# A decoder layer on eight cores: decay chain ahead of and between the first two weight chunks, constants made on GpSimd, two rotation adds on VectorE

**Profiler page.** The page is one execution under the profiler, slowest core; times in us unless marked ns, Lnnn a source line. Parts: engine busy times, 40 slices in busy tenths (PEclk is TensorE's granted clock), DMA queues, the critical chain, the costliest instruction groups (busy, mean ns, idle before and its releaser), DMA issues.

```text
span 296.6 us, 4254 instructions; the slowest of 8 cores (294.0 to 296.6 us)
## 1 busy us (share of the span) xinstructions
PE 280.9 (95%) x1403; PEld 223.0 (75%) x1411; DVE 271.4 (91%) x414; ACT 237.5 (80%) x446; POOL 51.9 (17%) x44
## 2 busy tenths in 40 slices
PE   6778899999999999999899999999999998989996
PEld 2456677777777878777688888888888876768885
DVE  2489799999999999998999989989999998999992
ACT  3389699779779788995999998987987786867840
POOL 1041016415235145050002101101101000000000
PEclk9979799999999999999999999999999999999999
DMA  6999999999969888989889999999987963899101
GB/s 156 275 352 338 348 328 345 333 341 323 325 233 283 257 299 281 284 302 296 313 233 303 335 344 336 350 348 317 305 291 272 301 225 133 276 296 323 66 0 35
DMA packets 13414, 82.30 MB, mean 277 GB/s; under 512 B 1744, under 2 KB 2256, under 8 KB 3920
## 3 DMA queue, kind: packets, MB, share of 16 engines
q1 hardware_dynamic: 13392, 82.03, 83.9%
HBM read 81.76 MB, written 0.26 MB: 277 GB/s over the span
## 4 chain that ended last, share of the span: by engine, by line
PE 61%; DVE 27%; DMA 4%; issue 3%; ACT 3%; SPq 1%; DVEq 0%; ACTq 0%
DVE w_low L593 17%; PE ps_proj L120 11%; PE ps_proj L122 11%; PE ps_proj L121 10%; PE ps_out L120 5%; PE ps_out L121 5%; PE ps_out L122 5%; PE ps_turn L1069 4%; DMA raw<-in_v 4%; PE ps_score L1169 2%; PE ps_y L1180 2%; PE ps_y L1129 2%; ACT w_high L316 2%; PE ps_side L1069 1%; PE ps_score L1119 1%
## 5 line engine op out<-in xcount | busy, mean ns | idle before, releaser
L593 DVE TENSOR_TENSOR w_low<-raw,w_high 128x1024 fp32r<-128x1024 f32 x150 | 191.0, 1316 | 8.3 <-ACT w_high L316 8.1
L316 ACT ACTIVATE w_high<-raw 128x1024 fp32r<-128x1024 f32 x150 | 149.6, 1062 | 10.8 <-DMA raw<-in_k 3.6
L120 PE MATMUL ps_proj<-w_high,xt_high 128*128 128x512 f32 x152 | 67.1, 441 | 5.6 <-DVE w_low L593 3.3
L122 PE MATMUL ps_proj<-w_high,xt_low 128*128 128x512 f32 x152 | 61.3, 403 | 0.0
L121 PE MATMUL ps_proj<-w_low,xt_high 128*128 128x512 f32 x152 | 61.3, 403 | 0.0
L120 PEld LDWEIGHTS ps_proj<-w_high,xt_high 128*128 128x128 f32 x152 | 29.6, 195 | 16.0 <-DVE w_low L593 6.3
L122 PEld LDWEIGHTS ps_proj<-w_high,xt_low 128*128 128x128 f32 x152 | 29.7, 195 | 6.9
L121 PEld LDWEIGHTS ps_proj<-w_low,xt_high 128*128 128x128 f32 x152 | 29.7, 195 | 6.8 <-issue 1.7
L120 PE MATMUL ps_out<-w_high,left_high 128*128 128x512 f32 x76 | 32.3, 425 | 1.3 <-DVE left_low L753 0.9
L121 PE MATMUL ps_out<-w_low,left_high 128*128 128x512 f32 x76 | 30.1, 395 | 0.0
L122 PE MATMUL ps_out<-w_high,left_low 128*128 128x512 f32 x76 | 30.0, 395 | 0.0
(11 more groups left out here) (196 smaller groups left out, 412.4 us busy)
## 6 DMA issues: line engine op xcount, KB each, us to landing
raw<-in_gu SPq DMA_DIRECT2D x10, 1024.0 KB, 5.7
raw<-in_q SPq DMA_DIRECT2D x8, 1024.0 KB, 14.7
raw<-in_gate SPq DMA_DIRECT2D x8, 1024.0 KB, 13.7
raw<-in_o SPq DMA_DIRECT2D x8, 1024.0 KB, 8.2
raw<-in_xk SPq DMA_DIRECT2D x8, 1024.0 KB, 6.5
raw<-in_xv SPq DMA_DIRECT2D x8, 1024.0 KB, 7.2
raw<-in_xq SPq DMA_DIRECT2D x8, 1024.0 KB, 8.3
raw<-in_xo SPq DMA_DIRECT2D x8, 1024.0 KB, 7.4
```

The source lines that it names most:

```text
L120: pe.matmul(out, lh, rh, start=first, stop=False)
L122: return pe.matmul(out, ll, rh, start=False, stop=last)
L316: act.activation(w_high[:, c % SPLIT, half(h), :], raw[:, c % RAW, half(h), :], ACT.Copy).then_inc(act_high, 1)
L593: dve.tensor_tensor(w_low[:, c % SPLIT, half(h), :], raw[:, c % RAW, half(h), :], w_high[:, c % SPLIT, half(h), :].bitcast(F32), ALU.subtr ...
```

**Starting point.**

| what | value |
|---|---|
| median time, 3 runs | 298.07 us |
| time of the profiled execution | 298.39 us |
| span of its slowest core (core 6) | 296.6 us |
| spans of the eight cores | 294.0 to 296.6 us |
| busy share: TensorE, VectorE, ScalarE, GpSimd | 95%, 91%, 80%, 17% |
| slowest chain, share of the span | PE 61%, DVE 27%, DMA 4%, issue 3%, ACT 3% |
| 16 to 24 us: TensorE, VectorE, ScalarE busy; granted clock; DMA | 6.39, 7.80, 6.92 us of 8; 0.79; 348 GB/s |
| 24 to 32 us: the same | 5.95, 7.90, 7.59 us of 8; 0.93; 341 GB/s |
| 32 to 40 us: the same | 7.93, 6.30, 5.38 us of 8; 0.86; 341 GB/s |
| low part of one half chunk on VectorE, mean of 150 | 1.316 us |
| the product with the cosines on VectorE, 128 x 512 (timeline) | 0.68 us |
| softplus inputs, three VectorE operations in a row | from 19.54 to 21.03 us |
| loads of ScalarE function tables after 10 us | at 16.51, 21.30, 30.10 us, 1.28 us each |
| landing of the first k half, issued at 1.65 us | ScalarE starts on it at 6.77 us |

**Task.**

```python
q = (hidden_states @ Wq.T).reshape(B, L, H, D)       # H=32, D=128, HID=512
k = (hidden_states @ Wk.T).reshape(B, L, KVH, D)     # KVH=8
v = (hidden_states @ Wv.T).reshape(B, L, KVH, D)
q = _apply_rope(q, cos, sin); k = _apply_rope(k, cos, sin)   # x*cos + rot(x)*sin, cos and sin = two equal halves
dt = jax.nn.softplus(hidden_states @ Win.T + dt_bias)
A = -jnp.exp(A_log_bias)
g = dt * A
G = jnp.cumsum(g, axis=-1)                            # over the 128 tokens
decay = jnp.where(causal, jnp.exp(G[..., :, None] - G[..., None, :]), 0.0)
y_intra = jnp.einsum('bhnij,bhnjd->bhnid', scores * decay, xc)   # scores = q k^T, xc = v * dt
```

**Change tried.** The Win weights are loaded second and the rates third, ahead of the first key chunk. Identity, triangle and causal mask are made on GpSimd from zeros. The small product with Win and the softplus are placed ahead of chunk k0's split and products, the cumulated sums between k0, v0 and q0. ScalarE loads the table of Exp after v0's copy. VectorE adds the two rotated parts of k0 and q0, GpSimd those of the others. The cosines are stored as one half. The warming matmuls are eight and two before, six and four after, the four now behind the Win product. Keys are turned after gate0 instead of after q0, and the decay logs of group 0 come before k1's products.

```diff
     @block.sync
         sp.dma_start(x_res[:, :], d["x"]).then_inc(ld_x, 16)
-        sp.dma_start(ident[:, :], d["ident"]).then_inc(ld_ident, 16)
+        sp.dma_start(win_raw[:, :, :], d["win"]).then_inc(ld_win, 16)
+        sp.dma_start(rates[:, :], d["rates"]).then_inc(ld_rates, 16)
...
     @block.scalar
+        def load_exp():
+            act.activation(warm, eps[:, :], ACT.Exp).then_inc(act_warm, 1)
...
         load_sqrt()
         deviations(0)
-        high(0, (0,))
-        turn_tokens(0)
-        high(0, (1,))
         act.wait_ge(ld_win, 16)
         act.activation(win[:, :, 0, :], win_raw[:, :, :], ACT.Copy).then_inc(act_win, 1)
+        turn_tokens(0)
+        act.wait_ge(ld_rates, 16)
+        act.activation(minus_a[:, :], a_log, ACT.Exp).then_inc(act_dt, 1)
+        act.wait_ge(dve_softplus, 1)
+        act.activation(dt_e[:, :], dt_e[:, :], ACT.Exp).then_inc(act_dt, 1)
+        high(0)
+        act.wait_ge(act_dt, 2)
+        act.activation(dt_e[:, :], dt_e[:, :], ACT.Ln, bias=1.0).then_inc(act_dt, 1)
+        act.wait_ge(dve_softplus, 3)
+        act.activation(ln_dt[:, :], ln_dt[:, :], ACT.Ln).then_inc(act_dt, 1)
         position = 0
         high_due(position)
-        act.wait_ge(ld_const, 16)
-        act.activation(minus_a[:, :], col("A_log"), ACT.Exp).then_inc(act_dt, 1)
         high_due(position + 1)
-        act.wait_ge(dve_softplus, 1)
-        act.activation(dt_e[:, :], dt_e[:, :], ACT.Exp).then_inc(act_dt, 1)
-        act.wait_ge(act_dt, 2)
-        act.activation(dt_e[:, :], dt_e[:, :], ACT.Ln, bias=1.0).then_inc(act_dt, 1)
...
             if g == 0:
                 high_due(position)
-                act.wait_ge(dve_softplus, 3)
-                act.activation(ln_dt[:, :], ln_dt[:, :], ACT.Ln).then_inc(act_dt, 1)
-            if g in (0, 2):
-                store_v(g // 2)
-                store_k_turned(g // 2)
+                store_v(0)
+                load_exp()
+            if g == 2:
+                store_v(1)
+                store_k_turned(1)
...
-            if g >= 1:
-                exp_decay(g)
+            if g == 0:
+                store_k_turned(0)
+            exp_decay(g)
             gate_tanh(g)
             store_q_turned(g)
             high_due(position + 2)
-            if g == 0:
-                exp_decay(0)
...
     @block.vector
         normalise(0)
-        low(0, 0)
-        low_tokens(0)
-        low(0, 1)
         dve.wait_ge(act_win, 1)
         dve.tensor_tensor(win[:, :, 1, :], win_raw[:, :, :], win[:, :, 0, :].bitcast(F32), ALU.subtract).then_inc(dve_win, 1)
-        position = 0
-        low_due(position)
-        dve.wait_ge(ld_const, 16)
-        rope("k", 0)
+        low_tokens(0)
+        dve.wait_ge(ld_rates, 16)
         dve.wait_ge(pe_dt, 1)
...
-        low_due(position + 1)
+        low(0)
         dve.wait_ge(act_dt, 3)
...
+        position = 0
+        low_due(position)
+        cumulate()
+        low_due(position + 1)
+        dve.wait_ge(ld_const, 16)
+        rope("k", 0)
+        dve.wait_ge(pe_pieces, 1)
+        dve.tensor_copy(cum3[:, :], ps_y[0:3 * NH, 0:P]).then_inc(cum_ready, 1)
...
             rope("q", g)
-            if g == 0:
-                cumulate()
...
             turned.then_inc(dve_rope, 1)
+            if (kind, g) in ADDED_BY_DVE:
+                dve.wait_ge(dve_rope, rotated(kind, g))
+                dve.tensor_tensor(straight, straight, crossed, ALU.add).then_inc(rope_added, 1)
...
     @block.gpsimd
         pool.memset(zeros[:, :], 0.0).then_inc(pool_const, 1)
+        pool.wait_ge(pool_const, 1)
+        pool.affine_select(ident[:, :], zeros[:, 0:P], pattern=[[1, P]], compare_op=ALU.not_equal, fill=1.0,
+                           channel_multiplier=-1).then_inc(pool_const, 1)
...
+        pool.affine_select(upto[:, :], zeros[:, 0:P], pattern=[[-1, P]], compare_op=ALU.is_gt, fill=1.0,
+                           channel_multiplier=1).then_inc(pool_const, 1)
+        pool.affine_select(causal[:, :, :], zeros[:, :].rearrange("p (h s) -> p h s", h=HPG), pattern=[[0, HPG], [1, P]],
+                           compare_op=ALU.is_ge, fill=NEG, channel_multiplier=-1).then_inc(pool_const, 1)
...
-        add_rope("k", 0)
         for g in range(NG):
-            add_rope("q", g)
+            if ("q", g) not in ADDED_BY_DVE:
+                add_rope("q", g)
...
     @block.tensor
-        stay_warm(8)
-        pe.wait_ge(ld_ident, 16)
+        stay_warm(6)
+        pe.wait_ge(pool_const, 2)
         turn_tokens(0)
-        stay_warm(2)
-        project("k", 0)
         pe.wait_ge(dve_win, 1)
         pe.wait_ge(dve_xt, HALVES)
         few_columns(ps_decay, win, NH).then_inc(pe_dt, 1)
+        stay_warm(4)
+        project("k", 0)
+        pe.wait_ge(dve_softplus, 2)
+        pe.wait_ge(pool_const, 6)
+        pe.matmul(ps_score[:, 0:NH], upto[:, :], dt_g[:, :], start=True, stop=True).then_inc(pe_cum, 1)
         project("v", 0)
+        pe.wait_ge(dve_dt, 1)
+        pe.transpose(ps_y[:, 0:P], pieces[:, :], ident[:, :]).then_inc(pe_pieces, 1)
         for g in range(NG):
             project("q", g)
-            if g == 0:
-                turn_k(0)
-                pe.wait_ge(dve_softplus, 2)
-                pe.matmul(ps_score[:, 0:NH], col("upto"), dt_g[:, :], start=True, stop=True).then_inc(pe_cum, 1)
...
             project("gate", g)
             if g == 0:
-                pe.wait_ge(dve_dt, 1)
-                pe.transpose(ps_y[:, 0:P], pieces[:, :], ident[:, :]).then_inc(pe_pieces, 1)
-            else:
-                decay_logs(g)
+                turn_k(0)
+            decay_logs(g)
             (project if g < 2 else project_out)(*THIRD[g], amid={KH: lambda: turn_q(g)})
...
-            if g == 0:
-                decay_logs(0)
             scores(g)
```

More of the change, by code:

```diff
@@ L75 @@
 THIRD = [("k", 1), ("v", 1)] + [("o", g) for g in range(NG - 2)]
+ADDED_BY_DVE = {("k", 0), ("q", 0)}
 XO_LAG = 3
@@ L101 @@
 COLUMNS = {}
-for _name, _width in (("cos", P), ("sin", P), ("upto", P), ("causal", P), ("pick", NH), ("dt_bias", NH), ("A_log", NH),
+for _name, _width in (("cos", P // 2), ("sin", P), ("pick", NH),
                       ("gnorm", 1), ("ln_w", KT)):
@@ L110, in heads, with half_heads @@
     return tile.rearrange("p (h d) -> p h d", h=HPG)
+def half_heads(tile):
+    return tile.rearrange("p (s d) -> p s d", s=2 * HPG)
 def per_head(column):
@@ L150, in build @@
     ctx_high, ctx_low = sb("ctx_high", [P, KT, P], F32R), sb("ctx_low", [P, KT, P], F32R)
-    ident, const = sb("ident", [P, P]), sb("const", [P, NCONST])
+    ident, upto, const = sb("ident", [P, P]), sb("upto", [P, P]), sb("const", [P, NCONST])
+    rates = sb("rates", [P, 2 * NH])
     left_high, left_low = sb("left_high", [P, 2, WIDE], F32R), sb("left_low", [P, 2, WIDE], F32R)
@@ L193, in build @@
     ld_raw = [sem(f"ld_raw{i}") for i in range(RAW)]
-    ld_first, ld_x, ld_ident, ld_const, ld_win, ld_ctx, ld_mask, ld_router = (
-        sem(f"ld_{s}") for s in ("first", "x", "ident", "const", "win", "ctx", "mask", "router"))
+    ld_first, ld_x, ld_rates, ld_const, ld_win, ld_ctx, ld_mask, ld_router = (
+        sem(f"ld_{s}") for s in ("first", "x", "rates", "const", "win", "ctx", "mask", "router"))
     ld_pos = [sem(f"ld_pos{i}") for i in range(POS_RING)]
@@ L207, in build @@
     pool_const, dve_softplus = sem("pool_const"), sem("dve_softplus")
-    dve_rope, pool_rope, pe_tk, act_tk, pe_tq, act_tq, act_v = (
-        sem(s) for s in ("dve_rope", "pool_rope", "pe_tk", "act_tk", "pe_tq", "act_tq", "act_v"))
+    dve_rope, rope_added, pe_tk, act_tk, pe_tq, act_tq, act_v = (
+        sem(s) for s in ("dve_rope", "rope_added", "pe_tk", "act_tk", "pe_tq", "act_tq", "act_v"))
     act_tanh, dve_gate, pe_decay, act_decay, pe_score, dve_prob, pe_y = (
@@ L230, in col @@
         return const[0:rows, COLUMNS[name]]
+    dt_bias, a_log = rates[:, 0:NH], rates[:, NH:2 * NH]
     def half(h):
@@ L285, in _ @@
                 sp.dma_start(raw[:, 0, half(1), :], d[kind][g][:, half(1), :]).then_inc(ld_raw[0], 16)
-                sp.dma_start(win_raw[:, :, :], d["win"]).then_inc(ld_win, 16)
             else:
@@ L405, in store @@
                 if g == 0:
-                    act.wait_ge(pool_rope, 2 + NG)
+                    act.wait_ge(rope_added, 2 + NG)
                 else:
@@ L655, in rope @@
             straight, crossed = summands[kind]
-            dve.tensor_tensor(heads(straight), heads(tile), col("cos").unsqueeze(1).broadcast_to([P, HPG, P]), ALU.mult)
+            dve.tensor_tensor(half_heads(straight), half_heads(tile), col("cos").unsqueeze(1).broadcast_to([P, 2 * HPG, P // 2]),
+                              ALU.mult)
             swapped = tile.rearrange("p (h t d) -> p h t d", h=HPG, t=2)
@@ L779, in _ @@
         normalise(0)
-        low(0, 0)
-        low_tokens(0)
-        low(0, 1)
         dve.wait_ge(act_win, 1)
```

(53 more changed lines are left out.)

**Forecast.** The wait for chunk v0 bounds the start until 14.49 us, then VectorE sets the pace to 48 us. Terms 1.5 + 0.5 + 1.0 + 1.5 - 1.4 - 1.0 give 2.1 us off: 296.0 us, between 294.3 and 297.7 us.

**After the run.** The edit hardly moved the run time (-0.21%).

The changed kernel takes 297.62 us (median of 12 runs, 296.48 to 298.32) against 298.15 us of the kernel before measured beside it (12 runs, 297.65 to 298.53): a ratio of 0.9979, 95% interval 0.9970 to 0.9987, so 0.5 to 0.6 us faster. The forecast was 2.1 us faster.

The account below looks back on a forecast made before the run.

Parts of the forecast that it names:

- What leaves VectorE's list after 14.5 us, 1.5 + 0.5 us: VectorE after the wait for v0: softplus inputs, 1.49 us, leave; about 0.5 us of dt, product and floor move into that wait.
- The pieces, 1.0 us saved with GpSimd's add gone: VectorE's pieces: one copy took 1.18 us beside GpSimd's add, its neighbours 0.18 us; without that add about 1.0 us is saved.
- VectorE's idle time before the seventh chunk's split, 1.5 us won: VectorE's 1.70 us idle at 36.20 us, behind ScalarE's wait for the queries' transpose, should nearly go; counted as 1.5 us.
- Two adds on VectorE, 1.4 us paid: Added work on VectorE: two adds, about 0.7 us each with their waits, a cost of 1.4 us.
- ScalarE about 1 us late for v0: ScalarE has Exp, k0's high part and two Ln before v0, so reaches it at 15.5 instead of 14.49 us.
- The loads stay ahead, so the gain should last to the end: Loads, at 338 GB/s or one chunk in 3.1 us, stay ahead of the splits, so the 2.1 us should last.

**Why the prediction came out wrong.**

The main cause of the measured outcome: the change itself is worth about 1.9 us, close to the 2.1 us forecast (2.4 us at the first output store of the last core, in the profiled executions), and 1.0 to 1.4 us of that was given back at the very end by a fetch of TensorE's instructions among the output stores. Three measurements bear on the size.

- With TensorE's stream shortened by the one wait that the change had added, and nothing else touched, the kernel took 296.62 us where the kernel before took 298.54 us (one run, 1.9 us). On another chip the slowest core of the undisturbed die ended at 295.95 against 297.7 us (medians of 8 and 17 runs, 1.8 us). With the wait, on a third set of runs, it took 297.62 against 298.15 us (0.5 us). The difference is 1.3 to 1.4 us, if the gain is the same on each chip.
- The reverse needs no such step: the kernel before with one idle wait more in TensorE's stream was slower by 1.0 us, interval 0.4 to 1.6 us, than the kernel before beside it.
- In the profiled execution of the changed kernel the three cores with the fetch needed 3.9 to 4.7 us from their first store to the end, and the five without it 2.8 to 2.9 us, where all cores of the kernel before need 2.8 us.

The Trainium skill (Runtime: NRT & Kernel Launch, Instruction fetch mechanics) says that an engine's sequencer refills its instruction memory by its own DMA queue in blocks of 16 KiB, 256 instructions. The trace agrees: each packet of the queue q8 has 16,384 bytes, and a core shows 11 of them without the added wait, and with it 11 or 12. The page also calls the cost of crossing a block mostly hidden. What the first eleven cost, no run here separates; for the twelfth, on the cores that fetch it among their stores, the measurement decides: it is not hidden, and costs the kernel 1.0 to 1.4 us.

The steps, one by one:

- *What leaves VectorE's list after 14.5 us, 1.5 + 0.5 us.* Right. The softplus inputs end at 10.4 us, in the wait for the weights, and the operation that took 1.06 us beside GpSimd's add takes 0.19 us.
- *The pieces, 1.0 us saved with GpSimd's add gone.* Right: from the first of them to the next split it takes 1.3 us (18.44 to 19.74 us), where it took 2.3 us (27.36 to 29.67 us). Moving the chain is enough for it: with the adds left on GpSimd and the chain moved it takes 1.3 us as well (18.46 to 19.76 us), since the pieces then lie ahead of the adds.
- *VectorE's idle time before the seventh chunk's split, 1.5 us won.* It fell from 1.70 to 0.41 us, by 1.3 us.
- *Two adds on VectorE, 1.4 us paid.* The size is right (0.69 us each), and the forecast had their benefit in its terms for the pieces and the idle time. It did not have that they decide whether the rest of the change pays at all. With the chain moved and the adds left to GpSimd the cores ended at 295.85 us, as late as before (295.75 us), against 294.35 us. GpSimd's add of the queries then lay beside four splits of VectorE and took 5.58 us instead of 1.3 us, VectorE stood idle for 3.44 instead of 0.60 us ahead of the seventh chunk's split, and the turned queries were copied 0.9 us later (33.57 against 32.66 us on the same core). The adds alone, with the chain where it was, gave 0.1 to 0.4 us, which is not clear of noise. So, as far as this goes, the rest of the change without the adds, or the adds without the rest, is worth next to nothing, and both together, with the fetch gone, 1.4 us in the median core and 1.8 to 1.9 us in the slowest.
- *ScalarE about 1 us late for v0.* On the slowest core of each kernel it was 0.28 us late (14.77 against 14.49 us), and VectorE's split of v0 began 0.26 us later than before (15.84 against 15.58 us). With 0.3 for this term, and 1.3 for the idle time, the sum would have been 2.6 us, and the last core did issue its first store 2.36 us earlier. But the forecast read all its terms on one core, the slowest of the kernel before, and the cores differed: over the eight, the median start of v0's split moved from 15.1 to 16.0 us, 0.9 us late as forecast, and the median core issued its first store 1.2 us earlier. So the slowest core gained more than the median because the spread of the cores shrank, from 2.6 to 0.6 us at the first store. The forecast had nothing on that, and why it shrank stays open; that the last core's gain came so near to the forecast is in part luck.
- *The loads stay ahead, so the gain should last to the end.* This is the step that failed. It lasted to the first output store, 293.86 against 291.50 us at the latest, and not to the end of the stores. The forecast followed the loads and the engines and put nothing for the 2.8 us from the first output store to the end, in which the stores share the DMA engines with such a fetch. On the slowest core the stores were waited for 3.3 us instead of 1.4 us: one DMA engine carried the 16 KB for 0.93 us, and then came eight store packets that took 0.05 to 0.13 us each where they take 0.046 us elsewhere.

The time of the kernel is that of its slowest core, so a delay that hits three cores in eight, as in the profiled execution, can be paid in nearly every run: 11 of the 12 runs had a slowest core of 294.9 us or more, and only the remaining one, with 294.7 us, took 296.48 us.

**What to carry to other kernels.**

Count the instructions of each engine, waits included, when a change moves less than it should, and look at the packets of the instruction queues after the last computation: here one superfluous wait brought a block fetch into the output stores. When a change frees an engine early, check the gain again at the first output store and at the end, on all cores. Keep an add with two inputs in SBUF away from GpSimd while VectorE runs a series of such operations: in this kernel it was worth more on VectorE (1.5 us in the median core), even where VectorE is the limit. And read a forecast's terms on all cores, not on the slowest alone, when their starts differ by more than the gain that is forecast.

**What the hardware showed that was not expected.**

- An instruction fetch and the data share DMA engines: one packet of 16,384 bytes held an engine for 0.93 us, and that core's last store packets came through at 294.9 us, where a core that had issued its stores 0.03 us later but had no such packet was through at 293.3 us. In the changed kernel the twelfth packet came on three of eight cores of the same program, at 292.3 to 293.3 us, and with 24 instructions more in TensorE's stream at 290.1 us on one core and at 296.1 us on another.
- GpSimd's add of 128 x 512 took 1.3 us, 3.60 us or 5.58 us, by what VectorE ran when it was issued: 1.3 us next to products with an input in PSUM, 3.60 us next to two splits in a row and 5.58 us next to four (3.6 and 5.58 us on all eight cores), and in both cases it ended 1.1 to 1.2 us after the last of them. In the other order VectorE's operation on 32 columns waited 0.9 us for GpSimd's add to end. The Trainium skill (SBUF — State Buffer, Who interferes with whom) says that a VectorE instruction with two SBUF inputs contends with a GpSimd instruction that reads SBUF, that the shared ports are an exclusive lock, and that the order of issue decides who blocks. The trace agrees with both orders: the splits and the operation on 32 columns each have two inputs in SBUF. It shows besides that back-to-back instructions of VectorE kept GpSimd out for the length of the series.
